# The first and the last five iterations of a four-stream pipeline, ordered by strings of letters

## The chip, the cores and the metric

One core of a Trainium2 chip runs the kernel. The metric is the device time of one execution in microseconds (us). The five engines are TensorE (PE in the profile), VectorE (DVE), ScalarE (ACT), GpSimd (POOL) and SyncE (SP), which only issues copies. Each takes its own instructions in the order in which they were written, and they wait for each other by semaphores.

## What is computed

32 graphs of 256 nodes with 256 features pass four layers, each followed by a residual sum and a layer norm; all graphs share one adjacency matrix.

```python
x = layernorm(x + L0(x, adj))   # 8-head attention, masked by adj, and an output product
x = layernorm(x + L1(x, adj))   # deg * (x @ Wi.T + b) + adj @ (x @ Wj.T)
x = layernorm(x + L2(x, adj))   # graph attention: softmax(leaky(e_src + e_dst), masked) @ (x @ W)
x = layernorm(x + L3(x, adj))   # the same with 4 heads, elu, an output layer of the same kind,
                                # a two-layer feed-forward part and a layer norm of its own
```

## The kernel before

One graph is worked on as 128 partitions x 2 x 256. The work of a graph is cut into some 90 steps in four streams: `a` is the attention layer L0, `b` the layers L1 and L2, `c` the four heads of L3, `d` its output layer, feed-forward part and norms. A step such as `("a", "scores", 0)` is a function of the graph `g` and an index `k`, and most steps have a part on several engines: TensorE computes a score matrix in PSUM, VectorE adds the mask and finds the extreme, ScalarE takes the exponential, VectorE inverts the sum, GpSimd divides ("normalise"), TensorE turns the result ("turn"), ScalarE copies it back. b3.z0 below means step z with index 0 of stream b for graph 3; graphs count from 0 to 31.

The order is written out by hand. `TABLE` (from line 42) gives for each step a place on each engine, in the order TensorE, VectorE, ScalarE, GpSimd, SyncE. A place of 247 means delay 2 and position 47: in iteration i the engine works on graph i - 2 in this step, and the steps of one iteration are sorted by position. `order` (line 148) makes that list for an engine. The delays reach from 0 (stream a) to 5 (the end of stream d), so `BEHIND` is 5, and graph g is in stream a in iterations g and g + 1, in b in g + 2 and g + 3, in c in g + 3 to g + 5.

`run` (line 355) writes an engine's program from it: iterations 0 to 4, which hold only the steps whose graph exists, then a hardware loop over iterations 5 to 31 (to 30 for SyncE), then the last five, again with the steps that exist. Here "the fill" is the first part and "the drain" the last. In both, the steps of one iteration stand in the order of the table, with holes where a stream has no graph yet or no more.

What the steps named later do:

- a.x, a.q, a.k, a.v: the graph's transposed input is split into a high and a low part, and q, k and v are computed in one PSUM bank (`bk_as`). ScalarE writes the high part of q and k (line 787), VectorE the low one (line 1074), and then SyncE copies each into a stacked layout with 12 DMAs (`stack`, line 433): 24 copies for each graph, one after the other in one queue. a.scores0 waits for all of them.
- a.scores, a.normalise, a.turn: eight heads, one after another, through one score bank (line 534), two buffers each for `a_s` and `a_p` (lines 1088, 805, 1335), and one turn bank (line 471), copied away in line 777. a.mix0 and a.mix1 (line 555) multiply four heads each with v; a.out (line 478) is the output product, and a.norm the first layer norm.
- b.x turns the normed graph (line 471, `bk_b`), b.z and b.near are L1, b.f to b.out L2 (lines 574, 487, 598, 478). b.x needs the norm of stream a and, by the bank `bk_b`, that VectorE has read b.out of the graph before. On GpSimd b.x makes `b_res` (line 1368), which VectorE needs for b.z0.
- c.x to c.join: lines 471, 634, 641, 574, 661, 487 and 689; d.scores to d.ffn2: lines 598, 471 and 478.

Set-up work hangs on the steps of the first graphs: b0.x holds a product (line 592) and, on GpSimd, the low part of the weights w3 (line 1321); VectorE folds weights in line 1001 behind each of a1.scores0 to 7 and a2.scores0 to 7, and after the last of these writes the low part of w5 (line 1051).

TensorE also runs idle passes: products that nobody reads, ahead of stream a's scores and turns of graphs 0, 1 and 2 (`idle_passes`, line 510). There are 30 ahead of a graph's scores0, before its wait, and 4 ahead of each other one.

Of the kernel before, what the change touches and what calls it, by code (L numbers as in the profile page):

```python
# [31 lines left out]
PE, DVE, SCALAR, POOL, SYNC = range(5)  # L32


class Signal:
# [6 lines left out]
    def at(self, g, k=None):  # L42
# [99 lines left out]
        ("norm3", 0, None, 546, None, 524, None),  # L142
        ("norm4", 0, None, None, 556, None, 503),
    ],
}


def order(engine):


    timed = sorted((place[engine] % 100, place[engine] // 100, stream, what, k)
                   for stream, steps in TABLE.items() for what, k, *place in steps if place[engine] is not None)
    return [(behind, stream, what, k) for _, behind, stream, what, k in timed]


def build(nc, x, xT, adj, Wq, bq, Wk, bk, Wv, bv, Wo, bo, W1i, W1j, b1m, W2, a2s, a2d,
          W3, a3, Wout, aout, Wf1, bf1, Wf2, bf2, gamma, beta, out):
    G, N, D = x.shape
# [12 lines left out]
    ORDERS = [order(engine) for engine in range(5)]  # L171
    BEHIND = max(behind for steps in ORDERS for behind, *_ in steps)
# [11 lines left out]
    with ExitStack() as ctx:  # L184
# [169 lines left out]

        def run(eng, engine, steps, end=G):

            def iteration(i, whole):
                for delay, stream, what, k in ORDERS[engine]:
                    if whole or 0 <= i - delay < G:
                        steps[stream, what](i - delay, k)  # L360

            for i in range(BEHIND):
                iteration(i, False)
            with eng.Fori(BEHIND, end) as i:
                iteration(i, True)
            for i in range(end, G + BEHIND):
                iteration(i, False)

        rows = lambda w: w.rearrange("(c p) o -> p c o", p=P)
        wide = lambda v: v.partition_broadcast(P)  # L370
# [20 lines left out]
        def _(sp):  # L391
# [58 lines left out]
            def store(g, _):  # L450

                sp.wait_ge(n4.done.sem, n4.done.at(g))
                sp.dma_start(graph_rows(out, g), c_out[:]).then_inc(stored.sem, 16)

            run(sp, SYNC, {
                ("a", "q"): stack(a_qs, (a_qh, a_ql, a_qh), ql_set, q_stacked),
                ("a", "k"): stack_first(stack(a_ks, (a_kh, a_kh, a_kl), kl_set, k_stacked)),
# [8 lines left out]
        def _(pe):  # L466
# [266 lines left out]
            def bx_first(g, k):  # L733
                bx(g, k)
                if isinstance(g, int) and g == 0:
                    u2_spread()

            run(pe, PE, {
                ("a", "q"): once(aq, (w_low_set, 1)), ("a", "k"): once(ak, (w_low_set, 2)), ("a", "v"): av_first, ("a", "scores"): a_scores,
                ("a", "turn"): a_turn, ("a", "mix"): a_mix, ("a", "out"): a_out,  # L740
# [12 lines left out]
        def _(act):  # L753
# [201 lines left out]
            def d_norm4(g, _):  # L955
                norm_apply(n4, g, c_n, c_out, (stored, stored.at(g, -1)))

            run(act, SCALAR, {
                ("a", "norm"): a_norm, ("b", "norm1"): b_norm1, ("b", "norm2"): b_norm2, ("d", "norm4"): d_norm4,
                ("a", "x"): after(ax, wkv_high), ("a", "q"): aq, ("a", "k"): ak, ("a", "v"): after(av, stack_first_keys, w1_high, adjT_copy),  # L960
# [479 lines left out]
```

## Time and profile before

| | us |
|---|---|
| median of 3 runs | 1798.61 (1797.7 to 1799.59) |
| the profiled execution | 1799.99 |
| its span, from the first to the last instruction | 1798.2 |
| TensorE busy | 1685.6 (94%) |
| VectorE busy | 1432.5 (80%) |
| ScalarE busy | 1376.6 (77%) |
| GpSimd busy | 1053.7 (59%) |
| mean granted clock of TensorE | 0.98 |

The span is cut into 40 slices of 45 us on the page; a digit is the busy share in tenths. The fill ends on TensorE at 219.8 us, the drain begins there at 1586.3 us. Busy time of TensorE is that of its matmuls, idle passes among them; their ends are modelled, and those of successive matmuls overlap a little.

### The profile page before, as it was taken

Reading aid. Unit: us, or ns where it says so; the run is one execution under the profiler, and the core shown is the slowest. Engines: PE = TensorE matmul, PEld = TensorE weight load, DVE = VectorE, ACT = ScalarE, POOL = GpSimd, SP = SyncE. Lnnn points to the kernel's source line nnn. Section 1 sums busy time; section 2 is a strip of 40 time slices with the busy share of each in tenths; the row PEclk is TensorE's granted clock in tenths of the full one; section 3 lists DMA queues with packets and bytes.
Section 4 is the critical chain, followed back from the end, with each engine's and each line's share of the span. In section 5 each row is a group of like instructions: output and inputs, shape, how many; then the busy total and the mean of one; then the engine's idle time right before and its main releaser. Section 6 shows DMA issues by size and latency. Waiting matters only on the chain.

```text
span 1798.2 us, 42187 instructions
## 1 busy us (share of the span) xinstructions
PE 1685.6 (94%) x11806; PEld 1500.7 (83%) x11806; DVE 1432.5 (80%) x4934; ACT 1376.6 (77%) x3664; POOL 1053.7 (59%) x1967
## 2 busy tenths in 40 slices
PE   6777999999999999999999999999999999998884
PEld 5665898888888898888888898888888898887763
DVE  3455788888888888888888888888888888887763
ACT  3545788888888888888888888888888888876552
POOL 2344566666766666666766666666766666664432
PEclk9888999999999999999999999999999999999997
DMA  6211111111111112211111111111111112100000
GB/s 196 66 48 47 39 49 50 53 53 53 45 39 39 39 46 52 53 53 53 44 40 39 40 47 53 53 53 53 44 39 40 41 47 53 47 12 7 7 7 12
DMA packets 70348, 83.03 MB, mean 46 GB/s; under 512 B 14880, under 2 KB 45216, under 8 KB 70304
## 3 DMA queue, kind: packets, MB, share of 16 engines
q1 hardware_dynamic: 69728, 81.72, 17.0%
q10 hardware_dynamic: 576, 0.79, 0.2%
q8 instruction: 20, 0.33, 0.1%
q14 instruction: 24, 0.20, 0.0%
HBM read 23.73 MB, written 8.39 MB: 18 GB/s over the span
## 4 chain that ended last, share of the span: by engine, by line
PE 65%; POOL 12%; DVE 11%; issue 8%; ACT 4%; POOLq 0%; DVEq 0%; ACTq 0%; DMA 0%; SPq 0%
PE bk_cm L574 9%; PE bk_as L487 8%; PE bk_cm L487 7%; PE bk_h L689 5%; PE bk_d L478 4%; POOL a_p L1335 4%; PE bk_at L555 4%; PE bk_b L478 4%; PE bk_at L471 4%; PE bk_ct L471 3%; PE bk_at L478 3%; POOL norm_rstd L1294 3%; PE bk_b L574 3%; DVE a_s L1088 3%; POOL c_res L1373 2%
## 5 line engine op out<-in xcount | busy, mean ns | idle before, releaser
L1335 POOL TENSOR_SCALAR a_p<-a_p,a_inv 128x256 f32<-128x256 f32 x512 | 280.6, 562 | 83.9 <-DVE a_inv L1102 83.9
L805 ACT ACTIVATE a_p<-a_s,a_max 128x256 f32<-128x256 f32 x512 | 253.8, 499 | 32.8 <-DVE a_max L1088 17.3
L1088 DVE CUSTOM_DVE_ANT_0 a_s<-bk_as,neg 128x256 f32<-128x256 f32 x512 | 196.1, 420 | 84.0 <-PE bk_as L534 71.5
L1335 POOL TENSOR_SCALAR c_s<-c_s,c_inv 128x256 f32<-128x256 f32 x256 | 121.2, 487 | 182.6 <-DVE c_inv L1197 182.6
L1345 POOL TENSOR_SCALAR c_nf<-neg,c_f 128x256 f32<-128x256 f32 x256 | 119.7, 484 | 136.9 <-DVE c_f L1181 136.9
L777 ACT ACTIVATE a_pT<-bk_at 128x512 f32<-128x512 f32 x256 | 151.0, 590 | 63.0 <-PE bk_at L471 62.6
L471 PE MATMUL bk_at<-ident,a_p 128*128 128x128 f32 x1024 | 156.0, 275 | 9.2 <-ACT a_pT L777 8.4
L487 PE MATMUL bk_cm<-c_pT_h,wh_h 128*128 128x256 f32 x512 | 156.4, 305 | 3.1 <-DVE c_el L1207 2.9
L1292 POOL TENSOR_TENSOR norm_ve<-norm_mv,eps 128x2 f32<-128x2 f32 x160 | 58.2, 364 | 168.8 <-DVE norm_mv L1067 168.7
L689 PE MATMUL bk_h<-w_h,c_hT_h 128*128 128x258 f32 x512 | 148.0, 289 | 2.3 <-DVE c_hT_l L1212 2.3
L825 ACT ACTIVATE c_s<-c_s,c_nm 128x256 f32<-128x256 f32 x256 | 127.4, 503 | 27.8 <-DVE c_s L1149 27.8
L689 PE MATMUL bk_h<-w_l,c_hT_h 128*128 128x258 f32 x512 | 145.2, 284 | 0.0
L487 PE MATMUL bk_cm<-c_pT_l,wh_h 128*128 128x256 f32 x512 | 144.9, 283 | 0.0
L487 PE MATMUL bk_cm<-c_pT_h,wh_l 128*128 128x256 f32 x512 | 144.6, 282 | 0.0
L689 PE MATMUL bk_h<-w_h,c_hT_l 128*128 128x258 f32 x512 | 144.6, 282 | 0.0
L534 PE MATMUL bk_as<-a_ks,a_qs 96*128 96x256 f32 x512 | 123.7, 324 | 20.0 <-issue 13.5
L471 PEld LDWEIGHTS bk_at<-ident,a_p 128*128 128x128 f32 x1024 | 121.5, 141 | 19.9 <-ACT a_pT L777 11.4
L1294 POOL TENSOR_TENSOR norm_rstd<-norm_ve,minus_half 128x2 f32<-128x2 f32 x160 | 119.5, 747 | 12.5
L1144 DVE CUSTOM_DVE_ANT_0 c_s<-bk_ct,c_nf 128x256 f32<-128x256 f32 x256 | 97.6, 418 | 28.9 <-PE bk_ct L661 27.4
L1297 POOL TENSOR_SCALAR norm_nb<-norm_mv,norm_rstd 128x1 f32<-128x1 f32 x320 | 96.9, 318 | 33.2 <-POOL norm_rstd L1294 33.2
L1149 DVE SCALAR_TENSOR_TENSOR c_s<-c_s 128x512 f32<-128x512 f32 x160 | 110.8, 692 | 0.0
L574 PE MATMUL bk_cm<-w_h,x3T_h 128*128 128x512 f32 x256 | 107.2, 419 | 3.1 <-DVE wh_l L1186 2.9
(227 smaller groups left out, 5959.4 us busy)
## 6 DMA issues: line engine op xcount, KB each, us to landing
a_qs<-a_qh SPq DMA_DIRECT2D x256, 64.0 KB, 2.0
a_ks<-a_kh SPq DMA_DIRECT2D x248, 64.0 KB, 2.0
a_xT<-in_xT_dram SPq DMA_DIRECT2D x32, 256.0 KB, 3.0
a_res<-in_x_dram SPq DMA_DIRECT2D x32, 256.0 KB, 2.7
a_qs<-a_ql SPq DMA_DIRECT2D x128, 64.0 KB, 2.0
out_dram<-c_out SPq DMA_DIRECT2D x32, 256.0 KB, 2.2
a_ks<-a_kl SPq DMA_DIRECT2D x124, 64.0 KB, 2.0
a_ks<-a_kh ACTq DMA_DIRECT2D x8, 64.0 KB, 2.0
```

Source lines behind the costliest of these rows:

```text
L471: last = pe.transpose(dst[:, c, r * P:(r + 1) * P], src[:, r, c * P:(c + 1) * P], ident[:])
L478: last = pe.matmul(dst[:, m, :], lhsT[:, k, m * P:(m + 1) * P], rhs[:, k, :], start=(k == 0), stop=(k == chunks - 1))
L487: last = pe.matmul(dst[:, m, :], a[:, k, m * P:(m + 1) * P], b[:, k, :], start=(n == 0), stop=(n == 2 * len(pairs) - 1))
L534: last = pe.matmul(bk_as[:, m, :], a_qs[:, h % HG, h // HG, m * P:(m + 1) * P], a_ks[:, h % HG, h // HG, :], start=True, stop=True)
L574: last = pe.matmul(flat, a[:, k, m * P:(m + 1) * P], b[:, k, :, :].rearrange("p a b -> p (a b)"), start=(n == 0), stop=(n == 2 * len(pairs ...
L689: last = pe.matmul(flat, a[:, h % 2, k, m * P:(m + 1) * P], b[:, h * DC + k, :], start=(h == 0 and n == 0), stop=(h == H3 - 1 and n == len ...
L777: act.activation(dst, src, ACT.Copy).then_inc(done.sem, 1)
L805: last = act.activation(a_p[:, h % 2, m, :], a_s[:, h % 2, m, :], ACT.Exp, bias=a_max[:, h % 2, m:m + 1], scale=-1.0, accum_out=a_sum[:, h ...
L825: last = act.activation(p[:, m, :], s[:, m, :], ACT.Exp, bias=nm[:, m:m + 1], scale=-1.0, accum_out=total[:, m:m + 1])
L1088: last = dve.tensor_tensor_reduce(a_s[:, h % 2, m, :], bk_as[:, m, :], neg[:, m, :], -SCALE, HUGE, ALU.add, ALU.min, a_max[:, h % 2, m:m + 1])
L1294: pool.tensor_tensor(n.rstd[:], n.ve[:], minus_half[:], ALU.pow).then_inc(n.powers_ready.sem, 1)
L1335: last = pool.tensor_scalar(p[:, m, :], p[:, m, :], inv[:, m:m + 1], 1.0, ALU.mult, ALU.mult)
```

## The change

The steps of the fill and of the drain are no longer taken iteration by iteration. For each engine a string gives, letter by letter, the stream from which the next step comes; within a stream the steps keep the order they had. The set of steps is the same, no step changes, and the loop between the two parts keeps its body. The strings differ from the old order by up to 20 places in the fill and 40 in the drain. The cut diff:

```diff
+FILL = {
+    PE: ("aaaaaaaaaaaaaaaaaaaaaaaaaaaaaaaaaaaaaaaabaabaaababaaaaaabaaaabaaaababbabcaacbacacabaccaaaccaaaaacaaa"
+         "abacaaabccaacbcaaabacbacabaccacaccaaaccaaacab"),
...
+    POOL: ("aaaaaaaaaaaaaaaaaaaaaabbaabaaaaababaaacbacaaaabcaaaaaacbccabaaaa"),
+    SYNC: ("aaaaaaaaaaaaaaaaaaa"),
+}
+
+DRAIN = {
+    PE: ("acacbccccdcacbacdccdbccdbdbcdbcabcccccccbcaccccbaccccdacbccddcbcbdbdccdcbccbcccbccbcccccccbdccdccbdb"
+         "ccdbcdcdccccccccccccccdcccdccdccdcdcdcccccccdddddd"),
...
+    SYNC: ("aaaadddddad"),
+}
...
-            def iteration(i, whole):
+            def merged(letters, iterations):
+
+                queues = {s: iter([(i - delay, what, k) for i in iterations for delay, stream, what, k in ORDERS[engine]
+                                   if stream == s and 0 <= i - delay < G]) for s in "abcd"}
+                for stream in letters:
+                    g, what, k = next(queues[stream])
+                    steps[stream, what](g, k)
+                assert all(next(queue, None) is None for queue in queues.values())
+
+            merged(FILL[engine], range(BEHIND))
+            with eng.Fori(BEHIND, end) as i:
                 for delay, stream, what, k in ORDERS[engine]:
-                    if whole or 0 <= i - delay < G:
-                        steps[stream, what](i - delay, k)
-
-            for i in range(BEHIND):
-                iteration(i, False)
-            with eng.Fori(BEHIND, end) as i:
-                iteration(i, True)
-            for i in range(end, G + BEHIND):
-                iteration(i, False)
+                    steps[stream, what](i - delay, k)
+            merged(DRAIN[engine], range(end, G + BEHIND))
```

TensorE's new order from its 40th step of the fill to the first scores of graph 3 reads: b0.x, a1.turn5, a2.k, b0.z0, a1.turn6, a2.v, a1.turn7, b0.z1, a1.mix1, b0.near, a1.out, a2.scores0 to 3, a2.turn0, b0.scores, a2.scores4, turn1, turn2, scores5, b0.turn, a2.turn3, scores6, mix0, scores7, b0.mix, a3.q, b0.out, b1.x, a2.turn4, b1.z0, c0.x, a2.turn5, a3.k, c0.f, b1.z1, a2.turn6, c0.f1, a3.v, c0.scores0, a2.turn7, b1.near, a2.mix1, c0.wh0, c0.scores1, a2.out, a3.scores0.

## Rows read from the trace of the kernel before

**Rows 1.** The page: the span in 40 slices, and a group of ScalarE's copies.
```profile
PE   6777999999999999999999999999999999998884
...
L777 ACT ACTIVATE a_pT<-bk_at 128x512 f32<-128x512 f32 x256 | 151.0, 590 | 63.0 <-PE bk_at L471 62.6
```

**Rows 2.** Busy time by stretches of the fill, the last a round of the loop.
```profile
core 0: us, PE busy (x) PEld busy (x) DVE busy (x) ACT busy (x) POOL busy (x), PEclk, DMA share, GB/s
86.30:107.10 20.80, 15.30 (x122) 13.58 (x122) 5.37 (x19) 6.90 (x18) 5.47 (x11) 1.00 0.41 102
107.10:152.60 45.50, 33.48 (x224) 27.93 (x225) 29.11 (x111) 21.71 (x61) 20.98 (x33) 0.85 0.18 47
152.60:197.80 45.20, 38.13 (x236) 31.37 (x237) 30.34 (x114) 30.37 (x87) 22.22 (x43) 0.92 0.19 47
197.80:219.80 22.00, 20.08 (x138) 18.33 (x138) 15.35 (x57) 16.62 (x46) 10.35 (x20) 1.00 0.01 2
270.50:321.20 50.70, 50.19 (x364) 45.13 (x368) 43.70 (x152) 42.61 (x116) 32.82 (x61) 1.00 0.17 47
```

**Rows 3.** Busy time by stretches of the drain.
```profile
1586.30:1629.00 42.70, 39.15 (x265) 33.36 (x264) 35.45 (x110) 30.13 (x78) 26.93 (x49) 1.00 0.03 7
1629.00:1672.60 43.60, 38.14 (x236) 33.17 (x236) 33.99 (x102) 27.62 (x66) 19.94 (x40) 1.00 0.02 7
1672.60:1716.00 43.40, 36.33 (x226) 31.59 (x226) 33.23 (x101) 25.88 (x62) 19.62 (x41) 1.00 0.02 7
```

**Rows 4.** Timeline of SyncE's issues (start us, us, what), graphs 2 to 4.
```profile
89.80 2.43 SPq L433 DMA_DIRECT2D a_qs<-a_qh  x4
...
135.19 2.42 SPq L433 DMA_DIRECT2D a_qs<-a_qh  x4
...
181.26 2.41 SPq L433 DMA_DIRECT2D a_qs<-a_qh  x4
```

**Rows 5.** Chain of waits of the fill: start us, us, what.
```profile
67.46 0.78 PE bk_as L534 x2
...
101.52 3.59 PE bk_h L510 x30
105.11 2.03 issue
...
117.97 1.40 PE bk_b L574 x6
```

**Rows 6.** Timeline of TensorE: start us, us, line, what, idle before and releaser.
```profile
152.61 0.77 PE L534 MATMUL bk_as<-a_ks,a_qs 96*128 96x256 f32 x2 [5.62 <-issue]
153.17 3.28 PE L478 MATMUL bk_b<-b_res,x 128*128 128x256 f32 x8
...
197.82 0.47 PE L534 MATMUL bk_as<-a_ks,a_qs 96*128 96x256 f32 x2 [0.66 <-issue]
```

**Rows 7.** Timeline of GpSimd around the low part of w3.
```profile
111.56 0.94 POOL L1335 TENSOR_SCALAR a_p<-a_p,a_inv 128x256 f32<-128x256 f32 x2 [6.35 <-DVE a_inv L1102]
...
122.14 2.87 POOL L1321 TENSOR_TENSOR w_l<-c_s,w_h 128x512 fp32r<-128x512 f32 x2
...
129.06 0.94 POOL L1335 TENSOR_SCALAR a_p<-a_p,a_inv 128x256 f32<-128x256 f32 x2
```

**Rows 8.** Timeline of VectorE: a fold beside that work and one after it.
```profile
122.51 1.37 DVE L1001 CUSTOM_DVE_ANT_0 c_pT<-c_nf,c_p 128x256 f32<-128x256 f32 x1
...
131.18 0.42 DVE L1001 CUSTOM_DVE_ANT_0 c_pT<-c_o,c_p 128x256 f32<-128x256 f32 x1
```

**Rows 9.** Timeline of ScalarE: the read of graph 3's q.
```profile
132.58 0.84 ACT L787 ACTIVATE a_qh<-bk_as,bqc 128x256 fp32r<-128x256 f32 x2 [2.20 <-PE bk_as L487]
```

**Rows 10.** Stretch with a31.turn7, mix1 and out: TensorE's work on their bank.
```profile
1602.00:1611.00 9.00, 3.61 (x28) 1.00 0.01 3
```

**Rows 11.** Waits of TensorE from 1629.0 to 1716.5 us: total us, times, longest.
```profile
PE bk_ct L471 <- ACT x L942: 4.5, 3, 2.4
PE bk_b L471 <- ACT b_s L825: 2.8, 2, 1.5
```

More of the change, by code:

```diff
@@ L144 @@
     ],
+}
+FILL = {
+    PE: ("aaaaaaaaaaaaaaaaaaaaaaaaaaaaaaaaaaaaaaaabaabaaababaaaaaabaaaabaaaababbabcaacbacacabaccaaaccaaaaacaaa"
+         "abacaaabccaacbcaaabacbacabaccacaccaaaccaaacab"),
+    DVE: ("aaaaaaaaaaaaaaaaaaaaaaaaaaaaaaaaaaaabaaabbbaaaabaaaabaaabaaababaacbacacbcbcaaccaaaacabacaaacaabacacb"
+         "aaccaacccbbccacacaaaccaaccabaacaccaacb"),
+    SCALAR: ("aaaaaaaaaaaaaaaaaaaaaaaaaaaaaaaaaaaaaaaaaabaabaaabaaabaaaaabaaabaaababaaabbcaaacabaacaccbaacaaaacaaa"
+         "aacaabaaaccbaabacacaccabaccabccacbcaaaaccaaa"),
+    POOL: ("aaaaaaaaaaaaaaaaaaaaaabbaabaaaaababaaacbacaaaabcaaaaaacbccabaaaa"),
[4 more added lines that the diff above has]
+         "ccdbcdcdccccccccccccccdcccdccdccdcdcdcccccccdddddd"),
+    DVE: ("ccbccccabccadcccdbcacbdccccbcdbccdcccbacccccbcccccbccccbcdcdbccbcdaccccbccdbcdccbcbccccbccccccbccdcc"
+         "bcdbccdcccccbccdcdcccccccccccccccdccdccccdccccccdcccdccccddddd"),
+    SCALAR: ("cbccaccbaccaacacddccbdbcadcbcdccabcccabcbccccbcdaccccccabcdccdcbdbbcdaccdcccbccbbccbcccccbcccdccddbc"
+         "cbcdbcdccdcccccbccccccccccdccddcccdcdccdcccccccccddddddd"),
+    POOL: ("acbccabccdbacdbcdaaccbcbcdaccbdcbdcbccbccdcbdcdcccccdcdcdcddd"),
+    SYNC: ("aaaadddddad"),
 }
```

## The prediction

> **What bounds the kernel now.** The page comes first: over the span TensorE is the busiest engine, but that is a mean. The slices show TensorE at 9 everywhere except in the first four, at 6 and 7, and in the last four, at 8 and 4 [rows 1]. So there are three regimes, and the view by stretches separates them. In the middle one round of the loop is 50.7 us with TensorE busy for 50.19 of them [rows 2]: no order of steps can help there, and the change leaves it alone. Before the loop, from 86.3 to 219.8 us, the four stretches have 5.5, 12.0, 7.1 and 1.9 us without a matmul, 26.5 us in all, and clocks of 0.85 and 0.92 in the two middle ones [rows 2]. After it, the stretches from 1586.3 to 1716.0 us have 3.6, 5.5 and 7.1 us [rows 3]. Only those pools can be tapped, and 1716.0 us on is nearly untouched: from c31's first step TensorE's order is the same but for two neighbours that swap.
>
> Which wait ends last in the head? TensorE is not the bound there. The a stream is: each graph's scores must wait until SyncE has issued 24 copies of q and k, one after the other. The first issue of graphs 2, 3 and 4 is at 89.80, 135.19 and 181.26 us [rows 4], their first scores at 107.14, 152.61 and 197.82 us [rows 5, 6]: 17.3, 17.4 and 16.6 us later. At graph 3 TensorE stands still for 5.62 us of it [rows 6]. The other part of the cycle, from a graph's first scores to the next graph's q, was 22.3 us for graph 1, with nothing else on the chip (67.46 to 89.80 [rows 4, 5]), 28.0 us for graph 2 and 28.6 us for graph 3.
>
> **The change in the head.** No instruction is added or removed, so the sum is of moved time only. I merged the four streams by the strings and by the table and set both orders side by side. The first 40 of TensorE's 145 steps are the same, as are all of SyncE's 19. Then b0's x goes ahead of graph 1's fifth turn (12 places earlier), z, z and near ahead of a1.out; b0's scores, turn, mix, out and b1.x go ahead of or right behind a3.q; c0's x to wh0 ahead of a3's first scores; b1.mix, b1.out, b2.x and c0.mix1 ahead of a4's.
>
> *Up to a2's first scores.* q of graph 2 keeps its place on all engines, so its copies still land by 107.1 us. TensorE gets z twice, 1.40 us each [rows 5], near with eight matmuls in place of six, and x with the one-off spread; I put the last three at 1.0, 0.6 and 0.9 us, 5.3 us in all. Some lie in its short waits of this stretch, 5.5 us with the one before the scores [rows 2]. Followed through the queues (z1 waits for b_res on GpSimd, which is behind a1's last normalise), out ends near 105.1 instead of 101.5 us. Then the 30 idle passes, 3.59 us [rows 5], which stay: they end at 108.7 us. The 2.03 us of waiting behind them are gone, and the first scores are 1.6 us late.
>
> *Graph 2 to q of graph 3.* Here four products of w3_l move out. They hold GpSimd from 122.14 to 127.7 us and a normalise behind them to 129.06 us [rows 7]; in the new order they lie near 98 to 104 us, where GpSimd has nothing of the a stream (its 6.35 us of waiting before 111.56 us). VectorE's folds beside them take 1.37 us instead of 0.42 [rows 8], 2 to 3 us in all, and that ends too. The Trainium skill ("SBUF — State Buffer", the part on the shared port pair) says that a VectorE operation with two SBUF inputs and a GpSimd operation that reads SBUF lock each other out; the folds have two SBUF inputs, and by that rule the trace agrees. Against it stands new work in the same queues: b0's norm1, scores, turn and mix, a1's norm and b1.x, on ScalarE about 0.6 us for each copy of a bank [rows 1] and about 1.0 us for an exp or a norm of two halves, some 7.7 us where 3.4 us lay. And one place is bad: b1.x needs b0.out's sum on VectorE, and on ScalarE b1.x's copy stands ahead of a3.q's. By hand q is read back near 135.3 instead of 132.58 us [rows 9] and the first issue is at 137.0 us, 1.8 us later than now. Plus 17.4 us gives 154.4; TensorE has 13 us of steps packed in front and is through at 155.4 us. First scores of graph 3: 155.4, 2.8 us late.
>
> *Graph 3 to q of graph 4.* Now 28.6 us, with b0.mix and b0.out in front of the scores, the first of them 3.28 us for eight matmuls, with the clock at 0.92 over the stretch [rows 2, 6]. In the new order 8 us less of TensorE's work and 3 us less of ScalarE's stand in this stage, and graph 3 has no idle passes. I take 22 us, graph 1's own figure; by hand it was 20. First issue at 177.4, first scores at 177.4 + 16.6 = 194.0 us, 3.8 us early. The bounds of this stage are 20 and 28.6 us.
>
> *To the loop.* The last stretch is 22.0 us with 20.08 us busy [rows 2]. The four steps moved out of it are b1.mix and out, c0.mix1 and b2.x, by my estimate 6 us (8, 8, 12 and 4 matmuls, of 0.2 us or a little less each); some 2 us come back as waits, because eight heads of a graph need about 15 us from first scores to mix in any order. So 18 us, and the loop begins on TensorE at 212.0 instead of 219.8 us. Head: -7.8 us.
>
> The rule that could speak against a hand plan is the clock. The rows show 0.85 and 0.92 in stretches with 12.0 and 7.1 us without matmuls, and 1.00 where TensorE is full [rows 2]. The Trainium skill ("TensorE: Matmul & The Clock Gate", on oscillation) says that idle stretches between bursts put the array on half its clock. So far the trace agrees. The long wait before graph 3's scores goes, so I add no loss; I book no gain either, since new waits arise before b1.x and c0.x.
>
> **The change in the drain.** Places 0 to 111 of TensorE's 150 hold the same steps before and after. Graph 31's last turn, mix1 and out go back 24, 26 and 29 places, from c28's stage to c29's, and b30 and b31 move up by up to seven. The three steps are 3.61 us busy [rows 10], 3.15 us without the overlap of their modelled ends. c28's stage is 42.7 us with 3.6 us idle: it loses 3.15 us of work and I give 0.5 us back as waiting: -2.6 us. c29's stage (43.6 us, 5.5 idle) takes the three in its waits, and its waits for b30's exp (up to 1.5 us) and for norm2 ahead of c30.x [rows 11] get shorter because b30 runs earlier: -1.0 net. c30's stage ends with the same two, the last of them 2.4 us; the two pairs are 7.3 us by their sums with one of c29.x [rows 11]: -1.0. What follows is kept as 82.2 us. Its orders on VectorE and ScalarE change by a place or two, norm4 of graph 30 by four; that costs nothing, because TensorE waits for c31's own chain there. Bounds for the drain: -9 (also half of the waits before 1716) and +4 (see the rivals). Drain: -4.6 us.
>
> **Sum.** The profiled execution took 1799.99 us, its span 1798.2. -7.8 and -4.6 give 1787.6 for such an execution. The runs' median, 1798.61, is 1.4 us lower, so 1786.2.
>
> **Rivals.**
> - *Only the drain gains.* In the head the chain of a stage may grow by all of ScalarE's b and c work in it: 22.3 us for graph 1's stage plus 7 us is 29.5 for graph 2's instead of the 28.3 I took (108.7 to 137.0), and 22.3 plus 5 us less the passes is 26 for graph 3's instead of 22. The loop then begins 5 to 7 us later than forecast, at 217 to 219 us. For it: the a stream's own chain is what the head waits for, and no part of it is shortened. Against it: the packed queues in front of a3 and a4. Head about -1.5, total 1798.61 - 6.1 = 1792.5.
> - *More is gained.* TensorE's idle time in the head halves: -13, with the clock at 1.00 giving back half of the 10 us or so at the lower level; the drain gives -7. 1778. Against it: the 30 passes and 24 serial copies for each graph stay.
> - *The foreign steps stand in the queue of the stream that sets the pace.* Where the chain of the a stream (head) or of c (drain) is the bound, each step of another stream ahead of it costs its full length. In the head a3's q then comes at 108.7 + 32.4 = 141.1, its scores at 158.5, a4's scores at 200.5 and the loop at 222.5 us: +2.7. In the drain c28's stage falls to its own period, 43.5 instead of 42.7, and graph 31's 3.15 us are added to c29's: +4. Sum 1798.61 + 6.7 = 1805.3. It decides if graph 3's first issue is later than about 141 us and c28's stage does not get shorter. For it: b1.x ahead of a3.q. Against it: in the drain TensorE is busy 39.15 of 42.7 us in c28's stage [rows 3], so it, not c's chain, is the bound there.
> - *Nothing moves.* The strings differ from the table's order for most steps behind the 40th, so this would need that each gain is lost by the next late step: 1798.6.
>
> **How the numbers follow.** Forecast, 0.46: 1786. Only the drain, 0.22: 1792.5, of which a third ends within 0.2%. More, 0.12: 1778. Queue in front of the pacing stream, 0.12: 1805. Nothing, 0.08: 1798.6. 0.2% is 3.6 us, about what a measurement of this kernel can tell from no change. Faster: 0.46 + 0.12 + 0.15 = 0.73; within: 0.07 + 0.08 = 0.15; slower 0.12. The range runs from 1777 to 1798: below it half of the "more" case is left out, above it the slower case.
>
> **What would show it.** TensorE's a4.mix, the first step of the loop, at 212 us (219.8 now); first issues of graphs 3 and 4 near 137 and 177 us; no GpSimd work of w_l beside the folds and those at 0.42 us; no idle time in front of graph 3's and 4's first scores; the a31.mix0 to c31.x distance at 125 instead of 129.7 us; the last 82.2 us unchanged (1716.0 to 1798.2); one round still 50.7 us. Wrong would be a first issue of graph 3 past 141 us, half-clock stretches as long as now, or a first round of the loop that gives time back because an engine other than TensorE comes in late.

## The result, and the profile after

The changed kernel takes 1780.68 us (median of 4 runs, 1776.3 to 1782.5) against 1799.1 us; the ratio is 0.9895, with a 95% interval of 0.9874 to 0.9915. That is 18.4 us less where 12.4 us were forecast. The profiled execution is the fastest of the four, 1776.3 us with a span of 1774.4, so its distance to the profile before, 23.7 us, is larger than that of the medians. The page has the same three regimes [rows 1]:

```profile
span 1774.4 us, 42187 instructions
...
PE 1676.8 (94%) x11806; PEld 1496.0 (84%) x11806; DVE 1429.5 (81%) x4934; ACT 1375.1 (77%) x3664; POOL 1052.4 (59%) x1967
...
PE   5788999999999999999999999999999999999885
```

The work is what it was, 11806 matmuls. TensorE is idle for 15.0 us less than before, and busy for 8.8 us less than its 1685.6 us: most of the time went out of waits, and a part out of the matmuls themselves, in stretches where the granted clock was higher. The view by stretches, cut at the same steps as [rows 2] (a2.q, a2.scores0, a3.scores0, a4.scores0, the first step of the loop, one round), columns as there:

```profile
86.10:107.70 21.60, 20.36 (x155) 18.10 (x155) 9.22 (x29) 8.53 (x22) 13.08 (x20) 1.00 0.39 99
107.70:152.70 45.00, 35.97 (x253) 30.92 (x253) 33.69 (x131) 25.56 (x75) 18.07 (x33) 0.96 0.18 48
152.70:189.70 37.00, 31.11 (x208) 25.79 (x209) 25.07 (x99) 27.67 (x78) 20.50 (x41) 0.95 0.23 58
189.70:205.40 15.70, 14.60 (x108) 13.26 (x108) 11.27 (x44) 13.35 (x37) 7.79 (x17) 1.00 0.01 2
256.00:306.70 50.70, 50.17 (x364) 45.12 (x368) 43.67 (x152) 42.59 (x115) 32.74 (x61) 1.00 0.19 47
```

The first two stretches are as long as before, 20.8 and 45.5 us then, but hold 33 and 29 more matmuls; the next two pay out: 37.0 instead of 45.2, and 15.7 instead of 22.0 us. The loop's first step is at 205.39 instead of 219.8 us, and a round is still 50.7 us.

In the drain [rows 3], cut at a31.mix0, c29.x, c30.x, c31.x and d31.scores:

```profile
1571.00:1610.60 39.60, 36.16 (x238) 31.10 (x237) 33.19 (x105) 28.95 (x76) 22.82 (x42) 1.00 0.06 14
1610.60:1654.20 43.60, 40.44 (x264) 35.27 (x264) 35.37 (x108) 28.24 (x68) 22.77 (x45) 1.00 0.02 7
1654.20:1698.50 44.30, 37.47 (x227) 32.61 (x227) 33.89 (x101) 26.41 (x62) 21.65 (x42) 0.96 0.02 7
1698.50:1744.30 45.80, 38.19 (x224) 32.91 (x224) 28.80 (x75) 24.51 (x57) 15.45 (x30) 0.93 0.02 7
1744.30:1774.40 30.10, 11.46 (x36) 8.07 (x36) 7.49 (x23) 5.94 (x14) 5.48 (x11) 0.71 0.05 18
```

c28's stage lost 3.1 us, c29's nothing, c30's grew by 0.9 us at a clock of 0.96. The fourth stretch, from c31.x to d31.scores, went from 49.7 to 45.8 us: this one was forecast unchanged. The last is 2.4 us shorter at a clock of 0.71 instead of 0.63.

SyncE's timeline, the first issues of graphs 2, 3 and 4 [rows 4], and TensorE's, the scores that wait for them [rows 6] and the loop's first step:

```profile
89.65 2.42 SPq L459 DMA_DIRECT2D a_qs<-a_qh  x4
...
135.00 2.41 SPq L459 DMA_DIRECT2D a_qs<-a_qh  x4
...
172.39 2.42 SPq L459 DMA_DIRECT2D a_qs<-a_qh  x4
```

```profile
101.79 1.89 PE L504 MATMUL bk_at<-wo,a_oT 128*128 128x256 f32 x8
103.33 3.93 PE L536 MATMUL bk_h<-wq_h 128*128 128x256 f32 x30
107.65 0.48 PE L560 MATMUL bk_as<-a_ks,a_qs 96*128 96x256 f32 x2 [0.38 <-issue]
...
152.67 0.47 PE L560 MATMUL bk_as<-a_ks,a_qs 96*128 96x256 f32 x2 [1.36 <-issue]
...
189.72 0.47 PE L560 MATMUL bk_as<-a_ks,a_qs 96*128 96x256 f32 x2 [0.83 <-issue]
205.39 1.07 PE L581 MATMUL bk_at<-a_pT,a_v 128*32 128x256 f32 x16
```

From issue to scores it is 18.0, 17.7 and 17.3 us, 0.3 to 0.7 us more than before; TensorE's idle time in front of the scores is 0.38, 1.36 and 0.83 us, where graph 3's was 5.62. SyncE's serial copies still set these three times: the new order filled the time under them.

### The profile page after: what moved, and what is told of

Read it like the earlier page. It is cut to its first block, busy times and chain, and to the rows that moved or that the text cites. A ratio compares the mean times of both kernels' runs of the same rounds, so it can differ in the third digit from the quotient of the medians.

```text
span 1774.4 us, 42187 instructions
## 1 busy us (share of the span) xinstructions
PE 1676.8 (94%) x11806; PEld 1496.0 (84%) x11806; DVE 1429.5 (81%) x4934; ACT 1375.1 (77%) x3664; POOL 1052.4 (59%) x1967
## 4 chain that ended last, share of the span: by engine, by line
PE 65%; POOL 11%; DVE 11%; issue 7%; ACT 3%; POOLq 0%; DVEq 0%; ACTq 0%; DMA 0%; SPq 0%
PE bk_cm L600 9%; PE bk_as L513 8%; PE bk_cm L513 7%; PE bk_h L715 5%; PE bk_d L504 4%; POOL a_p L1361 4%; PE bk_at L497 4%; PE bk_b L504 4%; PE bk_at L581 4%; PE bk_ct L497 3%; PE bk_at L504 3%; POOL norm_rstd L1320 3%; PE bk_b L600 3%; DVE a_s L1114 3%; POOL c_res L1399 2%
```

## The experiments

Orders are given as steps; the strings were spelled anew from them. Each is the changed kernel or the kernel before with one edit.

**The two ends apart.** First the new fill with the old drain: all strings of DRAIN spell the table's order, GpSimd's and SyncE's for instance:

```diff
 DRAIN = {
...
-    POOL: ("acbccabccdbacdbcdaaccbcbcdaccbdcbdcbccbccdcbdcdcccccdcdcdcddd"),
-    SYNC: ("aaaadddddad"),
+    POOL: ("caaccaabacbcacdbdcbdcccbcbccdbdcbdcccbcbccdbdcdccccccddcdcddd"),
+    SYNC: ("aaadadadddd"),
```

> Only the fill takes the new order, the drain goes iteration by iteration as before. Theory A (each end has its own gain, the head 14.4 us as the loop's start shows, the drain 3 to 4 us in c28's stage, and the rest of the profile's difference is TensorE's clock at the end): 1785 us, the loop begins at 205.4 us, 1716.0 to 1798.2 us as long as before. Theory B (the drain is worth the 7 to 9 us by which the two profiles differ after the loop): 1788 to 1790 us.

1787.53 us, ratio 0.9929 (0.9916 to 0.9943). And the new drain with the old fill, FILL's strings spelling the table's order:

```diff
 FILL = {
...
-    POOL: ("aaaaaaaaaaaaaaaaaaaaaabbaabaaaaababaaacbacaaaabcaaaaaacbccabaaaa"),
+    POOL: ("aaaaaaaaaaaaaaaaaaaaaaaaaaabaaaaababaaabaabcaaacaabacbcacaabaacb"),
```

> Only the drain takes the new order. Theory A: 1795.5 us, with c28's stage 3.1 us shorter and nothing gained in c29's and c30's. Theory B: 1790 to 1792 us, with a gain behind c31.x as well. Loop begins at 219.8 us under both.

1792.56 us, ratio 0.9965 (0.9953 to 0.9977). Against the 1799.25 us of the kernel before in the same round the fill is worth 11.7 us and the drain 6.7 us, together the whole 18.4. Theory A was too high for the fill and too low for the drain; theory B was the nearer one, and right that there is a gain behind c31.x. The fill first, columns as in [rows 2], with the new drain left out:

```profile
107.53:152.51 44.98, 36.03 (x253) 30.95 (x253) 33.41 (x131) 25.46 (x75) 18.40 (x33) 0.96 0.19 48
152.51:192.58 40.07, 33.84 (x208) 28.33 (x209) 25.68 (x99) 28.42 (x78) 21.13 (x42) 0.87 0.21 54
192.58:208.26 15.68, 14.60 (x106) 13.22 (x106) 10.86 (x43) 12.85 (x36) 7.30 (x16) 1.00 0.01 2
```

The same order as in the changed kernel, but graph 3's stage is 40.07 instead of 37.0 us, with a granted clock of 0.87 instead of 0.95. The loop begins at 208.26 us, 11.5 us earlier than before, which is about the fill's gain in the medians; 205.39 us was a profile with more of the upper clock. The whole fill, before and with the new order:

```profile
0.00:219.80 219.80, 166.82 (x1100) 144.10 (x1100) 115.08 (x447) 113.67 (x311) 81.69 (x152) 0.91 0.29 80
0.00:208.26 208.26, 163.90 (x1100) 142.90 (x1100) 114.12 (x448) 113.25 (x311) 82.59 (x155) 0.93 0.31 85
```

For the same 1100 matmuls TensorE is idle for 8.6 us less and busy for 2.9 us less, with a clock of 0.93 for 0.91. So about three quarters of the fill's gain are waits that went. The rest goes with the clock; no run holds the clock fixed to show it alone. The drain:

```profile
1586.10:1625.72 39.62, 36.13 (x237) 31.04 (x236) 33.16 (x105) 28.95 (x76) 22.90 (x42) 1.00 0.05 14
1625.72:1669.37 43.65, 40.48 (x264) 35.24 (x264) 35.31 (x108) 28.25 (x68) 23.18 (x45) 1.00 0.02 7
1669.37:1712.47 43.10, 36.12 (x226) 31.20 (x226) 33.88 (x101) 26.08 (x62) 21.65 (x41) 1.00 0.02 7
1712.47:1758.17 45.70, 38.03 (x225) 32.86 (x225) 28.80 (x75) 24.55 (x57) 15.52 (x30) 0.93 0.02 7
```

3.1 us in c28's stage and 4.0 us behind c31.x, and no more than 0.3 us in the two between. With the new fill and the old drain the last of these was 49.64 us long. So it was neither the clock nor a chance of one profile.

**The end of the drain.** The kernel before, with the new order only behind c31.x, cut to the moves that matter below (d30.scores, d30.turn, d30.ffn1 and d30.x also change places with a neighbour on VectorE, ScalarE or GpSimd):

```diff
 TensorE
-c31.turn2, c31.mix1, d30.ffn1
+c31.turn2, d30.ffn1, c31.mix1
 ScalarE
-c31.x, d29.norm4, c30.el2 ... c31.mix2, d30.norm4, c31.el2 ... c31.h2
+c31.x, c30.el2 ... c31.wh1, d29.norm4 ... c31.mix2, c31.el2 ... c31.h2, d30.norm4
 VectorE
-c31.el1, d30.norm3, c31.turn3, c31.mix2
+c31.el1, c31.turn3, c31.mix2, d30.norm3
```

> The kernel before, with the new order only behind c31.x in the drain: on TensorE d30.ffn1 goes ahead of c31.mix1, on ScalarE norm4 of graphs 29 and 30 go behind the steps of c30 and c31, on VectorE norm3 of graph 30 goes behind c31.turn3 and mix2. Theory A (these waits for GpSimd's power stood ahead of c31's chain, and this is the part of the drain's gain that the prediction put at nothing): c31.x to d31.scores on TensorE 45.8 us instead of 49.7, 1795.2 us. Theory B (the shorter end needs the earlier stages' new order, or is clock): no change, 1799 us.

1794.58 us, ratio 0.9975 (0.9965 to 0.9984), and the stretch took 45.68 us: theory A's numbers. Its reason is tested by moving the norms alone, with TensorE's and GpSimd's orders left as they were:

```diff
 ScalarE
-c31.x, d29.norm4 ... c31.mix2, d30.norm4, c31.el2
+c31.x ... c31.wh1, d29.norm4 ... c31.h2, d30.norm4
 VectorE
-c31.el1, d30.norm3, c31.turn3, c31.mix2
+c31.el1, c31.turn3, c31.mix2, d30.norm3
```

> The kernel before, where in the drain only norm4 of graphs 29 and 30 on ScalarE and norm3 of graph 30 on VectorE are moved behind the steps of c31; TensorE's order is the old one. Theory A (these steps wait for GpSimd's power with c31's chain behind them): c31.x to d31.scores 45.8 to 46.3 us instead of 49.7, 1795 us. Theory B (it is TensorE's swap of d30.ffn1 and c31.mix1): 49 us or more.

1796.38 us, ratio 0.9985 (0.9975 to 0.9995); the stretch took 47.05 us:

```profile
1716.63:1763.68 47.05, 37.95 (x224) 32.76 (x225) 28.24 (x75) 24.65 (x57) 14.90 (x30) 0.93 0.02 7
```

Neither theory's number came. 2.6 us of the 4.0 come from the norms, and by difference the other 1.4 us from the swap on TensorE and the small moves with it. The norms stood in two queues. ScalarE's timeline of the kernel before:

```profile
1758.47 1.09 ACT L942 ACTIVATE c_out<-c_o,norm_nb,norm_rstd 128x256 f32<-128x256 f32 x2 [4.42 <-POOL norm_nb L1297]
1759.47 0.61 ACT L777 ACTIVATE c_hT_h<-c_el 128x512 fp32r<-128x512 f32 x1
```

VectorE's, and the same steps with the norms moved, in a profile that runs 0.6 us later here:

```profile
1753.57 0.88 DVE L1245 SCALAR_TENSOR_TENSOR c_o<-c_p,norm_mv,gammar 128x256 f32<-128x256 f32 x2
1754.48 0.89 DVE L1252 SCALAR_TENSOR_TENSOR c_o<-c_o,norm_rstd,c_res 128x256 f32<-128x256 f32 x2
...
1757.06 0.68 DVE L1207 SCALAR_TENSOR_TENSOR c_el<-c_e,bk_cm 128x512 f32<-128x512 f32 x1
```

```profile
1754.78 0.68 DVE L1227 SCALAR_TENSOR_TENSOR c_el<-c_e,bk_cm 128x512 f32<-128x512 f32 x1
1755.37 0.88 DVE L1265 SCALAR_TENSOR_TENSOR c_o<-c_p,norm_mv,gammar 128x256 f32<-128x256 f32 x2
```

VectorE did d30.norm3 (lines 1245 and 1252) ahead of c31.turn3 and c31.mix2; behind them, c_el of c31.mix2 comes 2.9 us earlier. ScalarE stood for 4.42 us for GpSimd's power of d30's last norm, with c31.el2 queued behind it. But el2's input, that same c_el, was only there at 1757.7 us, so ScalarE's queue added the last 0.7 us of that wait and 1.0 us of norm4 itself. TensorE felt VectorE's queue first, at c31.mix3: of its waits in this stretch, 2.9 us by VectorE's c_el, the longest 2.1, are 0.7 us with the norms moved. Both norms moved in one run, so how the 2.6 us divide between the two queues is not shown.

```profile
PE bk_cm L487 <- DVE c_el L1207: 2.9, 2, 2.1
```

```profile
PE bk_cm L507 <- DVE c_el L1227: 0.7, 1, 0.7
```

**Graph 31's steps alone.** The kernel before, where only stream a's steps are held back in the drain, on ScalarE a30.norm among them:

```diff
 TensorE
-a31.turn6, c28.scores2, d27.turn, c28.wh3, a31.turn7 ... a31.mix1 ... a31.out
+d27.ffn2, a31.turn6, c28.turn3 ... c29.f1, a31.turn7, c29.scores0 ... b30.near, a31.mix1, c28.join3 ... c29.wh2, a31.out, c29.scores2
```

> The kernel before, where in the drain only graph 31's stream a steps are held back to where the new order has them; b, c and d keep the old order. Theory A (c28's stage is bound by TensorE, so the work taken out of it is the gain): a31.mix0 to c29.x 39.6 us instead of 42.7, c29's stage unchanged at 43.6 us, 1796 us. Theory B (b29, b30 and d27, which move up, make the gain): 42 us or more, 1798 us.

1804.03 us, ratio 1.0026 (1.0013 to 1.0040): slower. c28's and c29's stages:

```profile
1589.89:1631.20 41.31, 36.04 (x238) 31.09 (x237) 32.66 (x105) 28.77 (x76) 20.05 (x40) 1.00 0.02 8
1631.20:1682.12 50.92, 43.68 (x264) 37.85 (x264) 35.44 (x107) 28.59 (x68) 23.64 (x47) 0.93 0.02 6
```

The first is 1.4 us shorter, not 3.1, and the second 7.3 us longer, for 3.15 us of moved work. TensorE is busy for 5.5 us more in it, 3.15 of them the moved work, and the clock stood at 0.93 instead of 1.00; idle for 1.8 us more. Its longest wait is new, and so is what GpSimd does before it:

```profile
PE bk_ct L491 <- POOL c_s L1355: 3.9, 1, 3.9
```

```profile
1658.92 0.19 POOL L1312 TENSOR_TENSOR norm_ve<-norm_mv,eps 128x2 f32<-128x2 f32 x1 [4.97 <-DVE norm_mv L1087]
...
1660.83 0.93 POOL L1355 TENSOR_SCALAR c_s<-c_s,c_inv 128x256 f32<-128x256 f32 x2
```

GpSimd's divide for c29 stands behind the norm of a31.out, which waits 4.97 us for VectorE. Holding back a31 does not pay without the earlier places of b29, b30 and d27; what those would give alone was not run. Both theories of this run fall: it shows for neither part that it makes the gain by itself, and half of the change costs 5.0 us. This is the mechanism of the slower rival, in a kernel that is not the changed one.

**Where in the fill the gain is made.** Two mixed orders. In the first, each engine keeps the table's order up to graph 3's first scores and takes what is left in the new one:

```diff
 TensorE, behind a2.out
-b0.turn, a3.scores0, b0.mix, a3.scores1, b0.out ...
+b0.turn, b0.mix, b0.out, b1.x, b1.z0, c0.x, c0.f ... c0.scores1, a3.scores0 ...
```

> Each engine's fill keeps the old order up to the first scores of graph 3 and takes the rest in the new order; the drain is new. Theory A (the gain comes from doing b0, b1.x to near and c0's first steps while graphs 2 and 3 wait for their copies, so what was not done by then must be done later): graph 3's scores at 152.6 us, loop begins at 214 to 218 us, 1790 to 1794 us. Theory B (the new order of graph 3's and 4's own stages makes the gain, since up to graph 3's scores both kernels take 152.6 us): loop begins at 207 us or earlier, 1782 us.

1801.89 us, ratio 1.0009 (1.0000 to 1.0018), although the new drain is in it. Neither theory's number came, and the fault is in the design: what the new order has ahead of a3.scores0 was still to be done, and it stood in front of it.

```profile
106.22:169.18 62.96, 48.82 (x284) 39.47 (x285) 36.65 (x134) 26.20 (x72) 25.41 (x42) 0.84 0.13 34
169.18:211.98 42.80, 34.13 (x211) 28.43 (x209) 27.71 (x106) 30.11 (x85) 22.19 (x43) 0.84 0.20 50
```

Graph 3's scores came at 169.2 us instead of 152.7. What it shows is the price: the same b0 to c0 steps cost nearly nothing while the copies of a graph are under way, and hold graph 3 up by 16.5 us when that time has gone by. The other mix does the early part in the new order and all behind it by the table:

```diff
 TensorE, behind c0.scores1 and a2.out
-a3.scores0, a3.scores1, c0.wh1, c0.turn0, a3.scores2 ... b1.out, a3.mix1, c0.turn2, b2.x, a3.out, c0.mix1, a4.scores0
+a3.scores0 ... a3.turn4, c0.wh1 ... a3.out, b1.turn, c0.turn2, a4.scores0, b1.mix, c0.mix1, a4.scores1, b1.out ... b2.x
```

> The changed kernel, but in the fill the new order holds only for the steps that it puts ahead of graph 3's first scores; the rest of the fill follows the table's order. Theory A (the gain is made by what is done in the two windows of graph 2's and 3's copies): the loop begins at 208 to 211 us, 1781 to 1784 us. Theory B (the order inside graph 3's and 4's stages makes it): 216 us or later, 1790 us or more.

1787.59 us, ratio 0.9926 (0.9907 to 0.9946), 6.9 us above the changed kernel. The loop begins at 214.14 us, between the two theories:

```profile
105.61:150.92 45.31, 36.70 (x254) 31.62 (x253) 33.29 (x130) 25.13 (x73) 18.32 (x34) 0.92 0.19 47
150.92:192.12 41.20, 30.82 (x177) 24.54 (x177) 22.16 (x89) 26.39 (x75) 16.82 (x34) 0.75 0.21 52
192.12:214.14 22.02, 20.12 (x139) 18.34 (x139) 14.47 (x53) 15.61 (x41) 10.79 (x20) 1.00 0.01 1
```

Against the new drain alone (1792.56 us) the early part brings 5.0 us, and the later part the other 6.9. The loop's start says much the same. Up to graph 2's first issue of copies all these programs are the same, and yet that issue lies between 88.08 us (here) and 90.33 us in their profiles, so times are counted from it: the loop begins 130.0 us behind it in the kernel before, 126.1 us here and 118.6 us with the new fill alone. What the later part does: graph 3's stage has only 177 matmuls in it instead of 208, TensorE waits in it and its clock falls to 0.75, and what was left over makes the last stretch 22.02 us again instead of 15.68.

**GpSimd's block.** The changed kernel with w3's low part back behind graph 2's fourth normalise:

```diff
@@ bx_first
-                    pool.wait_ge(w3_high_set.sem, 1)
-                    for h in range(H3):
-                        last = pool.tensor_tensor(w3_l[:, :, h, :], ...)
-                    last.then_inc(w3_low_set.sem, 1)
@@ a_normalise
+                if isinstance(g, int) and g == 2 and h == 3:
+                    pool.wait_ge(w3_high_set.sem, 1)
...
```

> The changed kernel with one thing put back: GpSimd makes the low part of w3 behind graph 2's fourth normalise, where it stood before, and not beside b0.x. Theory A (this block of 5 us stood in stream a's chain): graph 3's first issue of copies at 138 to 139 us instead of 135.0, folds beside it at 1.4 us again, the loop begins 2.5 to 3.5 us later, 1783.5 us. Theory B (the copies' window of graph 2 and 3 absorbs it, what counted is where the b and c steps lie): within 1 us of the changed kernel, 1781.

1781.0 us, ratio 0.9901 (0.9886 to 0.9916), not to be told from the changed kernel. In its profile the first issue of graph 3 is at 137.40 us, or, counted from graph 2's, 2 us later than in the changed kernel; VectorE is busy for 36.19 instead of 33.69 us in graph 2's stage, with folds of 1.37 us again. The loop's start, 210.50 us, is 2.2 us later than the 208.26 us of the same fill above and 5.1 us later than in the changed kernel's profile; those two differ by 2.9 us themselves. The medians, with runs that spread by 4 to 6 us, show nothing. The direction of A is in the stage of graph 2, its size in the time stays open.

**What stands in front of a3.q.** The changed kernel with a3.q ahead of b1.x on ScalarE and VectorE. Two steps of stream a cannot pass each other by these strings, so a1.norm stayed ahead of it on ScalarE; and b0.out was left ahead of it on VectorE, other than the expectation says:

```diff
 ScalarE
-b0.mix, a1.norm, b1.x, a3.q
+b0.mix, a1.norm, a3.q, b1.x
 VectorE
-b0.out, a2.normalise5, b1.x, a3.q
+a2.normalise5, b0.out, a3.q, b1.x
```

> The changed kernel with q of graph 3 ahead of a1.norm and b1.x on ScalarE, and ahead of b0.out on VectorE. Theory A (b1.x in front of a3.q costs on SyncE's chain, but TensorE's packed queue ends at 151.3 us and hides it): first issue of graph 3 at 131.2 us instead of 135.0, its scores at 151.4 instead of 152.6, 1779.5 us. Theory B (the serial copies alone set graph 3's scores): scores at 148.9 us, 1777 us. Theory C (q is moved ahead, but the steps that now wait take it back): 1781 us.

1780.38 us, ratio 0.9890 (0.9874 to 0.9906): no difference. ScalarE read q at 130.23 us, 3.0 us earlier, but VectorE wrote its low part at 133.93, and the first issue was at 134.80 us, counted from graph 2's 0.9 us earlier, where theory A asked for 3.8. So b1.x held q for little; behind it VectorE held it almost as long, with the low part of w5 and b0.out:

```profile
131.81 0.18 DVE L1080 TENSOR_TENSOR w_l<-u,w_h 128x16 fp32r<-128x16 f32 x1
...
131.97 0.86 DVE L1186 SCALAR_TENSOR_TENSOR b_t<-bk_b,b_inv,x 128x256 f32<-128x256 f32 x2
...
133.76 0.25 DVE L1090 BATCH_NORM_AGGREGATE norm_mv<-norm_stats 128x2 f32<-128x6 f32 x2
133.93 0.84 DVE L1097 SCALAR_TENSOR_TENSOR a_ql<-bk_as,bqc,a_qh 128x256 fp32r<-128x256 f32 x2
```

**The idle passes of graph 2.**

```diff
-    LIVELY = 3
+    LIVELY = 2
```

> The changed kernel without the idle passes of graph 2 (90 of 270); graphs 0 and 1 keep theirs. Theory A (the 30 passes end at 107.3 us, when the copies have landed, and the groups of 4 lie in waits): graph 2's scores at 107.2 us, within 1 us of the changed kernel, 1781. Theory B (the passes keep the clock at its upper level): more stretches at the lower clock between 105 and 150 us, 1784 us or more. Theory C (the groups of 4 stand in the chain): graph 3's first issue 1.5 us earlier, 1779 us.

1776.71 us, ratio 0.9879 (0.9858 to 0.9900). The first issue of graph 3 is at 132.70 us, 2.3 us earlier, and 1.6 us earlier when counted from graph 2's: what theory C asked for. Its scores are at 149.25 us. The clock did fall, as B says (0.84 instead of 0.96 in graph 2's stage, which was still the shorter one, 43.22 instead of 45.0 us). The loop began at 203.56 us. It is the lowest median here, but its interval overlaps that of the changed kernel.

Two more on top of it. First w5's low part behind a3.k on VectorE:

```diff
@@ fold_u5, behind a2.scores7
-                for h in range(H3):
-                    last = dve.tensor_tensor(w5_l[:, rows, 0:D], ...)
+            def ak_first(g, k):
+                after(ak, masks, fold_b)(g, k)
+                if isinstance(g, int) and g == 3:
+                    w5_low()
```

> The changed kernel without graph 2's idle passes and with the low part of w5 (six operations of VectorE, 2.9 us) made behind a3.k instead of behind a2.scores7. Theory A (with these passes gone TensorE no longer covers SyncE's chain, so each us by which a3.q is written earlier comes through to graph 3's scores): q is still held by b1.x in front of it, first issue of graph 3 at 131 to 132 us instead of 132.7, its scores 16.6 us behind, 1775.5 us. Theory B (the six operations hide behind b0.out on TensorE anyway): 1776.7 us, as without the passes alone.

1776.98 us, ratio 0.9893 (0.9869 to 0.9918; one of the four runs took 1784.5 us and lifts it above what the median gives). The first issue came at 131.97 us as expected, but only 0.4 us earlier than without the move when counted from graph 2's, and the scores at 149.22 us: nothing was gained. Then a3.q ahead of both b steps as well:

```diff
 ScalarE
-a1.norm, b1.x, a3.q
+a1.norm, a3.q, b1.x
 VectorE
-b0.out, a2.normalise5, b1.x, a3.q
+a2.normalise5, a3.q, b0.out, b1.x
```

> The same, and a3.q ahead of b1.x on ScalarE, and a2's sixth normalise and a3.q ahead of b0.out on VectorE. Theory A (b0.out and b1.x in front of a3.q hold up SyncE's 24 copies): first issue of graph 3 at 129 us, 3.5 us earlier than without the passes alone, its scores at 145.6 to 147 us (TensorE's own queue may be what ends last then), 1773.5 to 1775 us. Theory C (what is pushed behind q, b1.x and the steps behind it, takes it back on TensorE): 1777 us.

1778.96 us, ratio 0.9899 (0.9882 to 0.9916): no gain, theory C. The first issue was at 130.37 us, and the last group of copies was issued by 148.3 us, yet the scores came at 153.09 us:

```profile
130.37 3.77 SPq L456 DMA_DIRECT2D a_qs<-a_qh  x4
...
145.84 2.49 SPq L456 DMA_DIRECT2D a_ks<-a_kl  x4
```

```profile
136.54 0.63 PE L494 MATMUL bk_ct<-ident,x 128*128 128x128 f32 x4 [1.50 <-issue]
144.04 0.38 PE L664 MATMUL bk_ct<-col_of,c_rows 128*128 128x4 f32 x2 [2.45 <-DVE c_rows L1199]
```

TensorE's own queue ends last now, as far as the trace shows: c0.f1 waits 2.45 us for VectorE, which is busy with the block that was moved there, and the stage ran at a clock of 0.78.

## Why the prediction was right, and where it missed

**The kind of gain was right.** The order helps at both ends and not in the loop; no instruction was removed. The head is the larger part, 11.7 of 18.4 us.

**Up to a2's first scores**: out was to end at 105.1 and ended at 103.7 us, so the 30 passes ended at 107.3 instead of 108.7 and the scores came at 107.65 us, with the copies.

**Graph 2 to q of graph 3**: forecast 137.0, measured 135.00 us, and 134.92 with the new fill alone. The reason given for the delay, b1.x ahead of a3.q on ScalarE, was nearly all wrong: with q moved ahead of it the issue came 0.9 us earlier. VectorE held it. Nor are all folds at 0.42 us: one beside GpSimd's a_xT_l took 1.38 us. GpSimd's block was of little use too, 2 us in a profile and nothing in the medians.

**The waits in front of the scores** went as described: 1.36 us for graph 3 where 5.62 stood. But TensorE's packed queue, which was to end at 155.4 us and to set these scores, was through before the copies were: they came at 152.5 to 152.7 us.

**Graph 3 to q of graph 4**: 22 us were taken. The changed kernel's profile has 19.7 us (152.67 to 172.39), but the new fill alone 22.4 (152.51 to 174.91), and four of the five other kernels with this order on TensorE 22.1 to 22.8; the fifth has 20.8. The term was right, and the 19.7 us are one profile's. **To the loop**: 18 taken, 15.7 measured in each of these kernels. The 2 us put back as waits did not come: the stretch is at the 15 us or so that the prediction named as the least for eight heads. With the fill alone the loop begins at 208.3 instead of 212.0 us. Of these 3.7 us, 2.9 are graph 3's earlier scores and 2.3 the last stretch, while graph 3's stage and graph 4's copies took 1.5 more than forecast. Those two are the mis-sized terms of the head's -7.8 us, which should have been about -11.7.

**The clock.** No gain was booked. For the same matmuls TensorE was busy for 2.9 us less in the fill, at 0.93 instead of 0.91; that is the part of the head's gain which the sum of moved time could not hold.

**c28's stage**: -2.6 forecast, -3.1 measured. **c29's and c30's**: -1.0 each forecast; 0 and -0.3 us measured in the drain-only kernel. The waits for b30's exp shrank, and others grew in their place.

**Behind c31.x** the prediction failed: "that costs nothing, because TensorE waits for c31's own chain there". It was 4.0 us. c31's chain was itself waiting, behind d30's norms in VectorE's and ScalarE's queues. The stretch was set aside because TensorE's order hardly changed. The moves on the other queues were read as "a place or two, norm4 of graph 30 by four", which leaves out norm4 of graph 29, nine places later on ScalarE. The drain's -4.6 us lies near the measured -6.7 by luck: 2.0 us were booked in two stages that gave 0.3, and nothing where 4.0 were.

**The rivals.** "Only the drain gains" falls with 0.9929 for the fill alone. "More is gained" forecast 1778 and lies nearer to the measured 1780.7 than the forecast of 1786; its reason, a clock of 1.00 in the head, is half seen: 0.96 and 0.95 for 0.85 and 0.92, and 0.96 and 0.87 in the other profile. The slower rival did not decide the changed kernel, but its mechanism is real: graph 31's steps held back alone cost 5 us, and graph 3's scores behind steps that came too late cost all that the drain had brought.

## What to carry to other kernels

Where the ends of a pipeline wait and its middle doesn't, look for work that can lie under a fixed chain (here 24 serial copies for each graph), and move the steps that belong together on all engines at once: of three kernels with half of an order, one was slower than none, and one lost in the fill what the drain had brought. Of a step that waits for a slow helper, ask on every engine what stands behind it in the queue: d29's and d30's norms, which nobody needed yet, cost 2.6 us ahead of the chain that ended the kernel, and a31.out's norm on GpSimd held a divide up in the same way. And count a stage as unchanged only after its order has been read on each engine, not on the busiest alone.

## What was not expected of the hardware

One program ran in 1776.3, 1779.6, 1781.8 and 1782.5 us with mean granted clocks of 0.984, 0.983, 0.980 and 0.978: the slower the run, the lower its clock. The same stage in the same order took 37.0 us at 0.95 and 40.1 us at 0.87. That the clock makes the whole of this spread is not shown.

Where an effect of 2 us can be seen follows from this. It is not in a median of four, and not in the time at which a profile's loop begins, which differs by 2.9 us between two profiles of one fill. It is in a distance inside one profile: from graph 2's first issue to graph 3's the same two profiles have 45.35 and 45.22 us, and the kernels with one edit 47.40 (w3's low part put back), 44.47 (q first) and 43.78 us (no idle passes of graph 2).
